# Leaving out waits that an engine has already made, and reordering the rest, in an eight-core decoder block

**Profiler page.** One profiled execution on the slowest core, in us unless ns is written; L12 is line 12 of the kernel. 1 busy time (PEld: TensorE's weight loads), 2 busy tenths in 40 slices (PEclk: granted clock), 3 DMA queues, 4 the chain that ended last, 5 costly groups with the idle time before them and its releaser, 6 DMA issues.

```text
span 115.6 us, 3588 instructions; the slowest of 8 cores (111.7 to 115.6 us)
## 1 busy us (share of the span) xinstructions
PE 103.3 (89%) x1376; PEld 79.6 (69%) x1376; DVE 74.4 (64%) x235; ACT 61.8 (53%) x138; POOL 38.5 (33%) x77
## 2 busy tenths in 40 slices
PE   5999987698578999999999979999996799999891
PEld 4787766476446775567665748866874689988890
DVE  5973535746675999989897623176157687078841
ACT  0517734454743796789975676785553146232230
POOL 6963061340590492924340191300021490000000
PEclk9999999999999999999999999999999955899999
DMA  2636522376339846196460000000000000000000
GB/s 68 160 73 171 95 71 69 73 166 150 128 105 264 288 118 186 24 166 231 132 187 0 6 0 6 0 0 6 0 9 3 0 0 0 6 0 0 0 0 23
DMA packets 5844, 8.61 MB, mean 74 GB/s; under 512 B 1193, under 2 KB 3673, under 8 KB 5817
## 3 DMA queue, kind: packets, MB, share of 16 engines
q0 software_dynamic: 1360, 4.48, 13.8%
q1 hardware_dynamic: 4018, 3.56, 12.5%
q10 hardware_dynamic: 450, 0.35, 1.3%
HBM read 7.60 MB, written 0.66 MB: 71 GB/s over the span
## 4 chain that ended last, share of the span: by engine, by line
PE 70%; SPq 10%; DMA 7%; DVE 4%; issue 4%; ACT 3%; POOL 0%; DVEq 0%
PE bank L1353 8%; DMA Qs<-q_scr 7%; PE bank L1188 7%; PE bank L1001 6%; PE bank L1170 6%; PE bank L997 6%; PE bank L1361 6%; SPq L461 5%; PE bank L1259 5%; PE bank L1149 4%; PE bank L1275 4%; PE bank L1237 3%; SPq L448 3%; PE bank L1294 2%; SPq L469 1%
## 5 line engine op out<-in xcount | busy, mean ns | idle before, releaser
L830 DVE TENSOR_REDUCE nmax<-bank 128x1 f32<-128x384 f32 (+1 forms) x32 | 19.0, 618 | 3.7 <-PE bank L1154 3.5
L665 ACT ACTIVATE prob<-bank 128x512 f32<-128x512 f32 x28 | 16.4, 596 | 5.0 <-PE bank L1170 4.6
L815 DVE TENSOR_REDUCE nmax<-bank 128x4 f32<-128x1024 f32 (+1 forms) x8 | 7.3, 953 | 8.0 <-PE bank L1071 8.0
L560 POOL TENSOR_TENSOR rstd<-veps,neghalf 128x2 f32<-128x2 f32 (+1 forms) x8 | 5.5, 690 | 20.2 <-DVE veps L769 20.1
L555 POOL TENSOR_SCALAR_AFFINE_SELECT prob<-prob 128x512 f32<-128x512 f32 x8 | 5.1, 639 | 17.1 <-ACT prob L665 17.0
L1353 PE MATMUL bank<-xownT,mw_sb 128*128 128x128 f32 x64 | 10.8, 333 | 0.0
L703 ACT ACTIVATE prob<-bank 77x512 f32<-77x512 f32 x16 | 8.7, 593 | 3.4 <-PE bank L1263 3.4
L1170 PE MATMUL bank<-Qs,Ks 83*128 83x128 bf16 x112 | 10.5, 220 | 0.0
L1353 PEld LDWEIGHTS bank<-xownT,mw_sb 128*128 128x128 f32 x64 | 10.1, 245 | 0.2 <-ACT hidden L749 0.2
L1170 PEld LDWEIGHTS bank<-Qs,Ks 83*128 83x128 bf16 x112 | 7.3, 98 | 2.9 <-issue 1.0
L1188 PE MATMUL bank<-prob,Vs 128*32 128x128 f32 x224 | 9.2, 279 | 0.0
(11 more groups left out here) (171 smaller groups left out, 229.6 us busy)
## 6 DMA issues: line engine op xcount, KB each, us to landing
mw_sb<-in_mw POOLq DMA_DIRECT2D x8, 512.0 KB, 5.8
Ks<-k_scr SPq DMA_DIRECT2D x8, 144.0 KB
Qs<-q_scr SPq DMA_DIRECT2D x4, 144.0 KB
late_sb<-in_late SPq DMA_DIRECT2D x1, 390.0 KB, 4.3
k_scr<-kparts SPq DMA_DIRECT2D x6, 64.0 KB, 2.1
x_sb<-in_x SPq DMA_DIRECT2D x2, 128.0 KB, 2.9
before_sb<-in_before POOLq DMA_DIRECT2D x1, 256.0 KB, 3.6
q_scr<-qparts SPq DMA_DIRECT2D x3, 64.0 KB, 3.0
```

The costliest lines, as they stand in the source:

```text
L665: act.activation(prob[n % PRB][:, i * S:(i + 1) * S], ps[k][:], ACT.Exp).then_inc(s_exp, 1)
L815: ins = dve.tensor_reduce(nmax0[n % 2][:, lt], four[:, :, cols], AX.X, ALU.max, negate=True)
L830: dve.tensor_reduce(nmax[n - NG][:, i:i + 1], ps[k][:, 0:key_blocks(n) * P], AX.X, ALU.max, negate=True)\
```

**Timings so far.**

- time before, median of 3 runs: 116.53 us (114.7 to 116.84)
- profiled execution, span of the slowest core: 115.6 us (cores 111.7 to 115.6)
- PE, PEld busy: 103.3 us (89%), 79.6 us (69%)
- DVE, ACT, POOL busy: 74.4 us (64%), 61.8 us (53%), 38.5 us (33%)
- DMA: 8.61 MB, mean 74 GB/s

**Reference program.**

```python
x = x + attn(layernorm(x), W_qkv, W_o)        # softmax(q k^T * scale - slopes * rel, causal) v
x = x + xattn(layernorm(x), ctx_768, ...)     # relu(softmax(q k^T * scale) v @ W1 + b1) @ W2 + b2
x = x + ffn(layernorm(x), gate_w, w1, w2)

def ffn(x, gate_w, w1, w2):                   # cap = 2 * 512 / 8 = 128
    probs = softmax(einsum('BTC,CE->BTE', x, gate_w))
    top_p, top_idx = top_k(transpose(probs, (0, 2, 1)), cap)
    xin = take_along_axis(x[:, None, :, :], top_idx[..., None], axis=2)
    h = gelu(einsum('BElC,ECH->BElH', xin, w1), approximate=False)
    y = einsum('BElH,EHC->BElC', h, w2) * top_p[..., None]
    return zeros((B, T, C)).at[b_idx, top_idx].add(y)
```

**Modification.** Each of SyncE, GpSimd, ScalarE, VectorE and TensorE gets a record of the highest count that it has waited for on each semaphore. The builder emits a wait only if the count is higher than the recorded one. Where several waits stand ahead of one instruction, some are put into another order. Three waits of VectorE ahead of the normalisations are dropped, and TensorE's wait for `s_ident` moves into the first step that reads it.

```diff
+        def waits_of():
+
+            seen = {}
+
+            def new(sem, count):
+                known = seen.get(id(sem), 0) >= count
+                seen[id(sem)] = max(count, seen.get(id(sem), 0))
+                return not known
+            return new
...
         @block.sync
         def _(sp):
+            new = waits_of()
...
-                sp.wait_ge(s_kscr[b], 16 * PARTS)
+                if new(s_kscr[b], 16 * PARTS):
+                    sp.wait_ge(s_kscr[b], 16 * PARTS)
...
             def first_norm(b):
-                dve.wait_ge(s_var1, b + 1)
                 dve.wait_ge(s_rstd1, b + 1)
...
+                if new(s_rankp, e // NG + 1):
+                    dve.wait_ge(s_rankp, e // NG + 1)
                 if e >= 2:
                     dve.wait_ge(s_rank, e - 1)
-                dve.wait_ge(s_rankp, e // NG + 1)
...
         @block.tensor
...
                 if k in held:
-                    pe.wait_ge(*held.pop(k))
+                    freed, n = held.pop(k)
+                    if new(freed, n):
+                        pe.wait_ge(freed, n)
...
             def first_max(n, *banks):
 
-                pe.wait_ge(s_q0T, 1)
-                pe.wait_ge(s_mask, 1)
-                pe.wait_ge(s_identb, 1)
-                pe.wait_ge(s_oneb, 1)
-                pe.wait_ge(s_aux, 16 * 2 * NG)
+                places = [(i, take(k, s_mx0free, n + 1)) for i, k in enumerate(banks)]
                 if n < G // 2:
-                    pe.wait_ge(s_kz, n + 1)
+                    if new(s_kz, n + 1):
+                        pe.wait_ge(s_kz, n + 1)
                 else:
-                    pe.wait_ge(s_kza, 1)
-                places = [(i, take(k, s_mx0free, n + 1)) for i, k in enumerate(banks)]
+                    if new(s_kza, 1):
+                        pe.wait_ge(s_kza, 1)
+                if new(s_q0T, 1):
+                    pe.wait_ge(s_q0T, 1)
+                if new(s_mask, 1):
+                    pe.wait_ge(s_mask, 1)
...
             def max_scores(n, i, k):
 
                 h, t = G * (n % NG) + i, late_tile(n)
+                to = take(k, s_mxfree, max_count(n) + i + 1)
                 if i == 0:
-                    pe.wait_ge(s_mask, 1)
-                    pe.wait_ge(s_identb, 1)
-                    pe.wait_ge(s_qfixed, 32)
-                    pe.wait_ge(s_kfixed, 48)
-                    pe.wait_ge(s_qstack[n % NG], 16)
+                    if new(s_qstack[n % NG], 16):
+                        pe.wait_ge(s_qstack[n % NG], 16)
                     for half in range(HALVES):
-                        pe.wait_ge(s_kstack[half][n % NG], 16)
-                to = take(k, s_mxfree, max_count(n) + i + 1)
+                        if new(s_kstack[half][n % NG], 16):
+                            pe.wait_ge(s_kstack[half][n % NG], 16)
+                    if new(s_qfixed, 32):
+                        pe.wait_ge(s_qfixed, 32)
+                    if new(s_kfixed, 48):
+                        pe.wait_ge(s_kfixed, 48)
+                    if new(s_mask, 1):
+                        pe.wait_ge(s_mask, 1)
+                    if new(s_identb, 1):
+                        pe.wait_ge(s_identb, 1)
...
-                for i, k in groups:
+                places = [(i, take(k, s_cmr, cross_step(t, p) + 1)) for i, k in groups]
+                if new(s_k2m, 1):
+                    pe.wait_ge(s_k2m, 1)
+                for i, to_bank in places:
...
-                for j in range(2):
-                    pe.wait_ge(s_h1[j], m + 1)
+                for j in reversed(range(2)):
+                    if new(s_h1[j], m + 1):
+                        pe.wait_ge(s_h1[j], m + 1)
```

More of the change, by code:

```diff
@@ L463, in read_q @@
             def read_q(g):
-                sp.wait_ge(s_qscr, 16 * PARTS)
+                if new(s_qscr, 16 * PARTS):
+                    sp.wait_ge(s_qscr, 16 * PARTS)
                 heads = slice(G * g, G * g + G)
@@ L530, in context_heads @@
                 ins.then_inc(s_k2m, 1)
-                pool.wait_ge(s_late, 48)
+                if new(s_late, 48):
+                    pool.wait_ge(s_late, 48)
                 pool.wait_ge(s_v2, 1)
@@ L641, in copy_values @@
             def copy_values(b, k):
-                act.wait_ge(s_vp, b + 1)
-                act.wait_ge(s_vpad, 4)
+                if new(s_vp, b + 1):
+                    act.wait_ge(s_vp, b + 1)
+                if new(s_vpad, 4):
+                    act.wait_ge(s_vpad, 4)
                 act.copy(Vs[:, span(half_tiles(b)), :, 0:HD],
@@ L655, in copy_negmax @@
                 g = n - NG
-                act.wait_ge(s_nmTp, g + 1)
+                if new(s_nmTp, g + 1):
+                    act.wait_ge(s_nmTp, g + 1)
                 h, lt = n % NG, late_tile(n) - TH
@@ L675, in copy_onT @@
                 tiles = Q_BLOCKS[m]
-                act.wait_ge(s_onTp, m + 1)
+                if new(s_onTp, m + 1):
+                    act.wait_ge(s_onTp, m + 1)
                 act.copy(onT[:, columns(tiles)], ps[k][:, 0:len(tiles) * P]).then_inc(s_onT, 1)
@@ L680, in copy_xnT2 @@
                 tiles = Q_BLOCKS[m]
-                act.wait_ge(s_xnT2p, m + 1)
+                if new(s_xnT2p, m + 1):
+                    act.wait_ge(s_xnT2p, m + 1)
                 act.copy(xnT[:, columns(tiles)], ps[k][:, 0:len(tiles) * P]).then_inc(s_xnT2, 1)
@@ L712, in copy_conT @@
                 tiles = M_BLOCKS[m]
-                act.wait_ge(s_conTp, m + 1)
+                if new(s_conTp, m + 1):
+                    act.wait_ge(s_conTp, m + 1)
                 act.copy(onT[:, columns(tiles)], ps[k][:, 0:len(tiles) * P]).then_inc(s_conT, 1)
@@ L805, in first_keys @@
             def first_keys(j, k):
-                dve.wait_ge(s_kp, 1)
+                if new(s_kp, 1):
+                    dve.wait_ge(s_kp, 1)
                 dve.tensor_scalar(kz[:, j], ps[k][:, 0:W], headmask[:, j:j + 1], None, ALU.mult).then_inc(s_kz, 1)
@@ L820, in first_negmax @@
                 dve.wait_ge(s_mx0free, n + 1)
-                dve.wait_ge(s_nm0pad, 2)
+                if new(s_nm0pad, 2):
+                    dve.wait_ge(s_nm0pad, 2)
                 if n >= 2:
@@ L884, in cross_negmax @@
                 dve.wait_ge(s_cmr, cross_step(t, *p) + 1)
-                dve.wait_ge(s_nmpad, 2)
+                if new(s_nmpad, 2):
+                    dve.wait_ge(s_nmpad, 2)
                 if t >= 2:
@@ L915, in third_norm @@
             def third_norm(m):
-                dve.wait_ge(s_var3, m + 1)
                 dve.wait_ge(s_rstd3, m + 1)
@@ L946, in probs @@
                 dve.wait_ge(s_pr, m + 1)
-                dve.wait_ge(s_prpad, 1)
+                if new(s_prpad, 1):
+                    dve.wait_ge(s_prpad, 1)
                 link(dve.tensor_copy(parts[0], strips(p)))
@@ L972, in _ @@
             for e in range(E):
-                dve.wait_ge(s_y, y_ready[e])
+                if new(s_y, y_ready[e]):
+                    dve.wait_ge(s_y, y_ready[e])
                 before_it = x_own if e == 0 else result[(e - 1) % 2]
@@ L1032, in queries @@
             def queries(b, k):
-                pe.wait_ge(s_wq, 2)
-                pe.wait_ge(s_xnT, b + 1)
+                if new(s_xnT, b + 1):
+                    pe.wait_ge(s_xnT, b + 1)
+                if new(s_wq, 2):
+                    pe.wait_ge(s_wq, 2)
                 if b == 0:
@@ L1042, in query_rest @@
             def query_rest(p, k):
-                pe.wait_ge(s_identb, 1)
-                pe.wait_ge(s_qpart, p + 1)
+                if new(s_qpart, p + 1):
+                    pe.wait_ge(s_qpart, p + 1)
+                if new(s_identb, 1):
+                    pe.wait_ge(s_identb, 1)
                 pe.matmul(ps[k][:, 0:W], negidentb[:], qparts[:, p], start=False,
@@ L1076, in first_negmax @@
             def first_negmax(n, k):
-                pe.wait_ge(s_nmp0, n + 1)
+                if new(s_nmp0, n + 1):
+                    pe.wait_ge(s_nmp0, n + 1)
                 to = take(k, s_nm0T, n + 1).bitcast(BF16)
@@ L1083, in first_scores @@
             def first_scores(n, *banks):
-                pe.wait_ge(s_nm0T, n + 1)
+                if new(s_nm0T, n + 1):
+                    pe.wait_ge(s_nm0T, n + 1)
                 places = [(i, take(k, s_exp0, 2 * n + i // 2 + 1)) for i, k in enumerate(banks)]
@@ L1107, in first_values @@
                 to = take(k, s_oT, n + 1)
-                pe.wait_ge(s_v, 1)
-                pe.wait_ge(s_causal0, 2 * n + 2)
+                if new(s_v, 1):
+                    pe.wait_ge(s_v, 1)
+                if new(s_causal0, 2 * n + 2):
+                    pe.wait_ge(s_causal0, 2 * n + 2)
                 probs = prob[n % PRB][:, 0:NG * W0].rearrange("p (t c r s) -> p t r c s", t=2, r=2, s=P)
@@ L1118, in values_in @@
             def values_in(b, k):
-                pe.wait_ge(s_wv, 16)
-                pe.wait_ge(s_xnT, b + 1)
+                if new(s_xnT, b + 1):
+                    pe.wait_ge(s_xnT, b + 1)
```

(53 more changed lines are left out.)

188 lines of the change are left out of this document (125 added, 63 removed).

**Outcome.** The changed kernel takes 115.65 us (median of 21 runs, 113.54 to 117.91) against 116.43 us for the kernel before (median of 21 runs), 0.8 us less.

What follows compares the result with a forecast made beforehand. After the opening TensorE was taken to bound the kernel. The sum was 116.5 - 1.4 (TensorE) - 0.3 (SyncE, ScalarE) + 0.4 (new order) = 115.2 us, with 113.0 to 117.0 us in 8 of 10 cases.

Steps and rivals of the forecast that it cites:

- 4.3 us of issue time: Whole chain that ended last: issue is 3.7% by the finer sum, 4.3 us, close to the ceiling of the saving.
- TensorE's removed waits: Repeated waits ahead of later maxima, values and cross scores: about a third of the 4.3 us issue, 1.4 us saved.
- TensorE bounds: After the opening: PE carries 70% of the chain, busy 89% of the span; removed waits save only sequencer stepping time.
- The price per wait: First block of maxima: about ten waits left weight loads idle 0.49 us, so near 0.05 us a wait.
- Why these waits were not hidden: Everywhere: the sequencer runs ahead while the array works, so most removed waits are hidden; dense-stretch gaps 0.00 to 0.09 us.
- SyncE's and ScalarE's removed waits: On SyncE and ScalarE, place not named: removed waits save perhaps 0.3 us more.
- The new order takes 0.4 us back: Reordered waits: already satisfied ones now stand behind the one that ends last, adding about 0.4 us.
- The rival, 118.5 us: Some forty hand-overs each step over one more 0.05 us wait, removed ones all hidden: 2 us added; no separate chance given.
- The opening, before 26 us: From 14 to 34 us the chain runs through SyncE's DMA issues and one 8.29 us transfer; removed waits shorten little.

**Why the prediction was right.**

The forecast of 115.2 us, within 2% of the kernel before, held: the median was 115.65 us, and 0.9895 times 116.43 is 115.2 us. It named TensorE as the bound and 4.3 us of issue time as the most that could be saved, and both held. Its sum took 1.4 us for TensorE's removed waits and 0.3 us for SyncE's and ScalarE's, and added 0.4 us for the new order. The first is about right in size, though guessed; the other two did not show, and that they nearly cancel is luck.

**TensorE bounds, and removed waits cost by being stepped over: right, and this is the main cause.** Leaving the waits out in the old order, without any reordering, gave a ratio of 0.992 (0.9872 to 0.9968). Changing only TensorE's steps behind 26 us, with every other engine as before, gave 0.9918 (0.9876 to 0.996). The same 825 matmuls between 37 and 91 us took 53.40 us before and 52.64 us with TensorE's later steps alone changed, on cores that agree to about 0.1 us. The price per wait, forecast at 0.05 us, was right as well: a wait that the matmul cannot carry itself goes into a wait instruction ahead of it, which holds up to two, and the next one follows 0.111 us behind.

**Why these waits were not hidden.** The forecast said that most would be, and most are: 136 wait instructions of TensorE went, which at 0.111 us each would be 15 us. The exposed ones stand in two kinds of place. Either the work queued ahead is shorter than the stepping, as with four small matmuls of 0.22 us ahead of a maximum with four wait instructions, which cost 0.20 us near 51 us, or the matmul waits for another engine and has nothing queued, as at the hand-overs near 66 to 68, 74 to 78 and 85 to 90 us, of 0.04 to 0.09 us each.

**The size of TensorE's term, 1.4 us: a third of the chain's issue time was a guess, and a fair one.** Of it, 0.76 us is seen directly behind 37 us. More lies between 26 and 37 us, where on core 3 the same steps went from 26 wait instructions to 14, but its size is known only roughly, as the transfers' arrival moves each core by 1 us and more there. The eight kernels profiled here show it on the least delayed core of each, from the first reader of the stacked keys to the 406th matmul: 9.5 to 10.2 us in the four that keep those waits and 9.2 to 9.3 us in the four that leave them out. With TensorE's later steps alone changed, the median core span over all executions fell from 113.1 to 111.75 us, by 1.35 us, which would leave 0.6 us for this stretch. But fewer cores had any low clock in those executions (43 of 96 against 134 of 232); on cores with a mean clock of 1.00 the median fell from 112.4 to 111.5 us, by 0.9 us, which would leave 0.2 us. So the term measured 0.9 to 1.35 us.

**SyncE's and ScalarE's removed waits, 0.3 us: not seen.** With only TensorE's later steps changed, the matmuls between 37 and 91 us took 52.64 us, as with all engines changed, and the median core span fell by 1.35 us; with the other engines changed as well and TensorE's opening left as before it fell by 1.3 us. SyncE's reads of the keys have a median issue of 0.765 us before and 0.766 after; nine waits went there but not one instruction, since each issue carries its wait. ScalarE's went from 69 to 21, but each is recorded with 17 ns, and the matmuls of the later stretch came no sooner for it. A share of 0.3 us outside that stretch is below what the whole times can tell apart.

**The new order takes 0.4 us back: wrong in its mechanism.** The forecast held that waits written behind the last to end are stepped over after the release. It is the other way round: the wait written first goes onto the instruction itself and is made last. The new order with every wait kept gave a ratio of 1.0009 (0.9964 to 1.0054): it lost 0.29 us in the later stretch, chiefly where the cross-attention's maxima take all banks at once near 62 and 75 us, and the whole did not gain. With the repeated waits gone the order hardly mattered: between 37 and 91 us the matmuls took 52.60 us in the old order and 52.64 us in the new. One effect of the order is left in the changed kernel, a gain of 0.07 us at the end, which all kernels with VectorE's new order of `s_rankp` and `s_rank` show (11.32 instead of 11.39 us from the 1306th matmul on) and no other. The rival, 118.5 us because forty hand-overs step over one more wait after their release, did not happen.

**The opening, before 26 us: rightly left out of the sum, but not harmless.** The forecast held that removed waits shorten little there, as the chain ran through SyncE's issues and a transfer. TensorE runs 1.5 us ahead by 22.5 us and then waits for the stacked keys, so nothing arrives. With the opening alone changed the kernel took 118.25 us, 1.5% over the kernel before by the medians of all executions: half the granted clock for 3.4 to 10.2 us on four of 8 cores after a pause of 1.80 to 2.02 us. Eight idle matmuls in the pause brought it to 1.0003 (0.9968 to 1.0037) and left no core low there. The changed kernel probably pays some of this: 19 of its 168 cores over all executions have a mean clock of 0.96 or less, before 4 of 368, and with the old opening put back none of 48, at 114.83 us. Where those 19 were slow no profile shows; the changed kernel's own profile has no low clock near 27 us.

The Trainium skill, page "TensorE: Matmul & The Clock Gate", section "HAM oscillation — how this bites in real kernels", says that a wait for a DMA between short groups of matmuls can bring the gate back to half rate, so that the next group starts cold. The trace agrees for the 1.80 to 2.02 us pauses here. But in the changed kernel's profile a pause of 2.40 us on core 0 was not followed by a low clock, nor was one of 2.04 us with the waits left out in the old order, so the pause's length alone does not decide it. The Trainium skill, page "Perfetto Trace Analysis", section "Identifying Dependency Chains", says that instructions waiting on multiple engines may get EventSemaphore instructions ahead of them for the additional waits. The traces agree, with 198 on TensorE before and 62 after.

What stays open: how much of the 1.2 us (0.7 to 1.7) the stretch from 26 to 37 us holds, 0.2 to 0.6 us by the figures above, and what decides which core falls to half clock.

**What to carry to other kernels.**

Count the wait instructions that a repeated wait adds on the engine that bounds the kernel, and look at them where little work is queued ahead or where a matmul follows a release; elsewhere they cost nothing here. The order of the waits that remain gained 0.07 us here. Before an idle stretch is made longer by speeding up what leads to it, check the granted clock behind it: time that could not arrive still cost 1.5% here. Eight idle matmuls in the pause took that loss away. In the changed kernel, putting the opening back as it was gave 114.83 us, the lowest median of all.

**What was not expected of the hardware.**

- A wait instruction of TensorE's sequencer is recorded with 51 ns, but the next starts 111 ns behind it; on ScalarE one is recorded with 17 ns, on VectorE with 21.
- With the opening alone changed, a pause of 1.80 to 2.02 us ahead of the stacked keys was followed on four cores by 1.2 GHz for 3.4, 6.8, 10.2 and 10.2 us, while the engine was busy again (3.00 of 3.00 us on core 3). The same 3.4 us at half clock near 92 us cost a core 1.0 us.
- Between 37 and 91 us the same 825 matmuls took 53.38 to 53.40 us on all 8 cores of the kernel before, while the 406th matmul started between 36.4 and 38.1 us, by the core.
